# A DLRM tower on eight cores: n2's bias added by VectorE with the tangent in place, pair rows copied ahead of low parts, registers loaded in n1

**Trace summary.** The page is one execution under the profiler, slowest core; times in us unless marked ns, Lnnn a source line. Parts: engine busy times, 40 slices in busy tenths (PEclk is TensorE's granted clock), DMA queues, the critical chain, the costliest instruction groups (busy, mean ns, idle before and its releaser), DMA issues.

```text
span 169.8 us, 2331 instructions; the slowest of 8 cores (167.6 to 169.8 us)
## 1 busy us (share of the span) xinstructions
PE 162.3 (96%) x859; PEld 138.9 (82%) x859; DVE 120.4 (71%) x159; ACT 97.6 (57%) x117; POOL 26.4 (16%) x21
## 2 busy tenths in 40 slices
PE   6958999999999999999999999999999999999983
PEld 5838999998888888888888888888888888888982
DVE  4462488772667875965668996888975699999721
ACT  3341677627836547446476975675442597778430
POOL 2500187000404014253130500000000000000000
PEclk9997899999999999999999999999999999999999
DMA  6889999999998998764658799999999767993000
GB/s 116 253 221 249 304 318 327 339 321 312 345 291 258 279 341 297 232 206 132 229 150 211 177 250 342 335 327 308 360 347 337 219 228 243 300 315 142 2 4 0
DMA packets 13010, 42.31 MB, mean 249 GB/s; under 512 B 2607, under 2 KB 2735, under 8 KB 12998
## 3 DMA queue, kind: packets, MB, share of 16 engines
q1 hardware_dynamic: 10694, 37.96, 69.6%
q0 software_dynamic: 2304, 4.20, 10.6%
HBM read 46.34 MB, written 0.00 MB: 273 GB/s over the span
## 4 chain that ended last, share of the span: by engine, by line
PE 90%; DMA 5%; issue 1%; DVE 1%; POOL 1%; ACT 0%; POOLq 0%; DVEq 0%
PE acc_ps L481 23%; PE acc_ps L479 23%; PE acc_ps L480 23%; PE fill_ps L361 6%; PE acc_ps L399 4%; PE acc_ps L398 4%; PE acc_ps L397 4%; DMA rows<-tables,lists 4%; DMA num_sb<-numbers 1%; PE acc_ps L367 1%; POOL rows L312 1%; PE acc_ps L473 1%; PE acc_ps L415 1%; PE acc_ps L394 0%; PE acc_ps L395 0%
## 5 line engine op out<-in xcount | busy, mean ns | idle before, releaser
L673 DVE TENSOR_TENSOR wsp<-wraw,wsp 128x1024 fp32r<-128x1024 f32 x69 | 83.2, 1223 | 24.3 <-ACT wsp L497 20.6
L497 ACT ACTIVATE wsp<-wraw 128x1024 fp32r<-128x1024 f32 x69 | 72.3, 1058 | 35.6 <-PE acc_ps L481 22.1
L479 PE MATMUL acc_ps<-wsp,X 128*128 128x512 f32 (+1 forms) x178 | 69.3, 389 | 0.0
L481 PE MATMUL acc_ps<-wsp,X 128*128 128x512 f32 (+1 forms) x178 | 67.6, 380 | 0.0
L480 PE MATMUL acc_ps<-wsp,X 128*128 128x512 f32 (+1 forms) x178 | 67.5, 379 | 0.0
L481 PEld LDWEIGHTS acc_ps<-wsp,X 128*128 128x128 f32 x178 | 33.5, 188 | 6.4
L480 PEld LDWEIGHTS acc_ps<-wsp,X 128*128 128x128 f32 x178 | 33.6, 189 | 5.9
L479 PEld LDWEIGHTS acc_ps<-wsp,X 128*128 128x128 f32 x178 | 33.5, 188 | 5.8
L312 POOL DMA_INDIRECT rem<-tables,lists x8 | 15.5, 1933 | 50.7 <-DMA rem<-tables,lists 35.8
L512 ACT ACTIVATE X<-fill_ps 128x512 fp32r<-128x512 f32 (+1 forms) x22 | 12.4, 567 | 18.4 <-PE fill_ps L361 18.4
L690 DVE TENSOR_TENSOR X<-fill_ps,X 128x512 fp32r<-128x512 f32 (+1 forms) x19 | 12.5, 661 | 9.0 <-ACT X L512 8.8
(11 more groups left out here) (77 smaller groups left out, 64.3 us busy)
## 6 DMA issues: line engine op xcount, KB each, us to landing
wraw<-units SPq DMA_DIRECT2D x69, 512.0 KB, 7.4
late<-late_bias SPq DMA_DIRECT2D x1, 640.0 KB, 8.2
and_bias<-and_bias_row SPq DMA_DIRECT2D x1, 512.0 KB, 8.0
pair<-dense SPq DMA_DIRECT2D x1, 324.0 KB
staged<-bias_rows SPq DMA_DIRECT2D x1, 141.1 KB
rows<-tables,lists POOLq DMA_INDIRECT x8, 10.9
rem<-tables,lists POOLq DMA_INDIRECT x8, 7.5
ident<-ident_in SPq DMA_DIRECT2D x1, 68.0 KB
```

The lines of the kernel that those rows point to most:

```text
L479: pe.matmul(ps, xhi, whi, start=not begun[r], stop=False)
L481: mm = pe.matmul(ps, xhi, wlo, start=False, stop=end)
L497: act.activation(wsp[:, u % SPLIT, 0, :], wraw[:, u % RAW, :], ACT.Copy).then_inc(w_hi, 1)
L673: dve.tensor_tensor(wsp[:, u % SPLIT, 1, :], wraw[:, u % RAW, :], wsp[:, u % SPLIT, 0, :].bitcast(f32), ALU.subtract).then_inc(w_split, 1)
```

**Old kernel.**

- median of 3 runs: 171.08 us (170.71 to 177.84)
- profiled execution: 171.75 us; span of its slowest core 169.8 us
- TensorE matmul busy: 162.3 us, 96% of the span, 859 matmuls
- TensorE's share of the chain that ended last: 90%
- TensorE weight loads busy: 138.9 us, 82%
- VectorE busy: 120.4 us, 71%
- ScalarE busy: 97.6 us, 57%
- DMA: 42.31 MB, mean 249 GB/s
- longest wait of TensorE named in its waits: 1.6 us, in the last stages

**Task.**

```python
e = stack([tbl_f[ids[:, f]] for f in range(8)], axis=1)        # (1024, 8, 1024)
x_not = take(e, not_idx, axis=1)                               # fields 2 and 3
t = tanh(relu(x_not @ Wn1 + bn1) @ Wn2 + bn2)                  # n1, then n2
iv = e.at[:, not_idx, :].set(t)

def pair_fuse(pairs, W1, b1, W2, b2):
    v = concatenate([take(iv, pairs[:, 0], axis=1), take(iv, pairs[:, 1], axis=1)], axis=-1)
    return relu(v @ W1 + b1) @ W2 + b2

and_out = pair_fuse([[0, 1], [2, 3]], Wa1, ba1, Wa2, ba2)      # a1, then part of z
or_out = pair_fuse([[4, 5]], Wo1, bo1, Wo2, bo2)               # o1, then part of z
z = (and_out.sum(1) + or_out.sum(1) + einsum("bfh,f->bh", iv, remaining)) / count
h = relu(concatenate([z, dense_ctx], 1) @ W_top1 + b_top1)     # t1
h = relu(h @ W_top2 + b_top2)                                  # t2
y = h @ W_top3
```

**Patch.** The bias matmuls of n2 go. n2's bias is broadcast from DRAM into a 128x1024 tile ahead of load 8; VectorE adds it to the sums and writes them to `rows`, and ScalarE takes the tangent there in place. The tile is later loaded again with a1's bias, behind a wait for n2's last add. At both ends of n2 the copies into the pair rows stand directly behind the adds, and the low parts that stood there, one of them from a unit earlier, stand behind the copies. The registers with the rows' numbers are loaded two units earlier, within n1. The transfers of late, dense and a1's bias change their order.

```diff
@@ -71,15 +71,15 @@
-BIAS_ROW = {"n2": 0, "z": 2}
+BIAS_ROW = {"z": 2}
 BIASES = 4
 BIAS_AT = 1
 LATE_BIAS = {"o1": 0}
 LATE_W3 = 2 * COLS
 LATE_COLS = LATE_W3 + T2
-LATE_AT = AT["o1", 0] + 2
-DENSE_IN_AT = LATE_AT + 2
-AND_BIAS_AT = AT["o1", 0]
+LATE_AT = AT["o1", 0] + 6
+DENSE_IN_AT = AT["o1", 0]
+AND_BIAS_AT = AT["o1", 0] + 4
 WARM_UPS = 28
 BIAS_IN = 6
 BLO = 64
@@ -132,7 +132,7 @@
 COUNT_AT = AT["n1", 1] + 2
 PAIRS_FROM = 2
 UNPAIRED_AT = AT["n1", 1]
-SOURCES_AT = AT["n1", 1] + 3
+SOURCES_AT = AT["n1", 1] + 1
 UNPAIRED_FROM = AT["n2", 0] + 4
@@ -146,7 +146,10 @@
 def low_splits_after(unit):
     o1_end, z_end = AT["a1", 1] - 1, AT["t1", 0] - 1
-    later = {o1_end - 1: [], o1_end: [o1_end + SPLIT - 1, o1_end + SPLIT],
+    n2_ends = [AT["n2", 1] - 1, AT["a1", 0] - 1]
+    later = {n2_ends[0] - 1: [], n2_ends[0]: [n2_ends[0] + SPLIT - 1, n2_ends[0] + SPLIT],
+             n2_ends[1] - 1: [], n2_ends[1]: [n2_ends[1] + SPLIT - 1, n2_ends[1] + SPLIT],
+             o1_end - 1: [], o1_end: [o1_end + SPLIT - 1, o1_end + SPLIT],
              z_end - 1: [], z_end: [UNITS - 2], z_end + 1: [UNITS - 1]}
     return later.get(unit, splits_after(unit))
@@ -164,7 +167,7 @@
 def read_by_act(stage):
-    return STAGES[stage][0] in TURNED + ("n2", "t1")
+    return STAGES[stage][0] in TURNED + ("t1",)
 def read_count(stage, result):
@@ -179,7 +182,7 @@
     return None
-def tower(nc, tables, units, bias_rows, and_bias_row, late_bias, dense, numbers, ident_in, y_dram):
+def tower(nc, tables, units, bias_rows, n2_bias_row, and_bias_row, late_bias, dense, numbers, ident_in, y_dram):
     f32, f32r, i32 = mybir.dt.float32, mybir.dt.float32r, mybir.dt.int32
     ALU, ACT, AX = mybir.AluOpType, mybir.ActivationFunctionType, mybir.AxisListType
     ctx = ExitStack()
@@ -198,7 +201,7 @@
         staged = sb("staged", [P, STAGED, COLS])
         pair = sb("pair", [P, ANDS, COLS])
         bias_sp = sb("bias_sp", [BSTACK, COLS + PICK], f32r)
-        and_bias = sb("and_bias", [P, H])
+        row_bias = sb("row_bias", [P, H])
         late = sb("late", [P, LATE_COLS])
         dense_sp = sb("dense_sp", [DSTACK, DCOLS], f32r)
         ident = sb("ident", [P, P + len(TURNED) * KC])
@@ -247,6 +250,7 @@
         act_read, dve_read = sem("act_read"), sem("dve_read")
         and_ready, placed = sem("and_ready"), sem("placed")
         and_bias_in, and_relu = sem("and_bias_in"), sem("and_relu")
+        n2_bias_in, nots_turned = sem("n2_bias_in"), sem("nots_turned")
         turned_hi, turned_lo = sem("turned_hi"), sem("turned_lo")
         y_cleared, y_ready, y_turned, y_out = sem("y_cleared"), sem("y_ready"), sem("y_turned"), sem("y_out")
@@ -289,11 +293,14 @@
                 load(u)
                 if u == 3:
                     sp.dma_start(bias_raw, bias_rows).then_inc(bias_in, 16)
+            sp.dma_start(row_bias[:, :], n2_bias_row.to_broadcast([P, H])).then_inc(n2_bias_in, 16)
             for u in range(RAW, UNITS):
                 if u == LATE_AT:
                     sp.dma_start(late[:, :], late_bias.to_broadcast([P, LATE_COLS])).then_inc(late_in, 16)
                 if u == AND_BIAS_AT:
-                    sp.dma_start(and_bias[:, :], and_bias_row.to_broadcast([P, H])).then_inc(and_bias_in, 16)
+
+                    sp.wait_ge(dve_read, 2 * NOTS)
+                    sp.dma_start(row_bias[:, :], and_bias_row.to_broadcast([P, H])).then_inc(and_bias_in, 16)
                 if u == DENSE_IN_AT:
                     sp.dma_start(dense_raw, dense).then_inc(dense_in, 16)
@@ -537,8 +544,9 @@
                 c = STAGES[i][1]
-                act.wait_ge(unit_done, u + 1)
-                act.activation(nots[:, r, c * COLS:(c + 1) * COLS], bank(i, r)[:, :], ACT.Tanh).then_inc(act_read, 1)
+                wait_read(act, i, r)
+                half = nots[:, r, c * COLS:(c + 1) * COLS]
+                act.activation(half, half, ACT.Tanh).then_inc(nots_turned, 1)
             split_w(0)
             split_w(1)
@@ -695,6 +703,11 @@
                 half = slice(c * COLS, (c + 1) * COLS)
                 dve.wait_ge(unit_done, u + 1)
+                if name == "n2":
+
+                    dve.wait_ge(n2_bias_in, 16)
+                    dve.tensor_tensor(nots[:, r, half], bank(i, r)[:, :], row_bias[:, half], ALU.add).then_inc(dve_read, 1)
+                    return
                 if name == "a1":
                     dve.wait_ge(and_bias_in, 16)
@@ -702,7 +715,7 @@
                         dve.wait_ge(fill_done, SUM_FILLS[0] + 1)
                     else:
                         dve.wait_ge(dense_split, 1)
-                    dve.tensor_tensor(pair[:, r, :], bank(i, r)[:, :], and_bias[:, half], ALU.add).then_inc(dve_read, 1)
+                    dve.tensor_tensor(pair[:, r, :], bank(i, r)[:, :], row_bias[:, half], ALU.add).then_inc(dve_read, 1)
                     return
                 if name == "z":
@@ -735,7 +748,7 @@
                     if FILLS[n].k0 == c * FB:
                         dve.wait_ge(row_in[slot], 16)
-                        wait_read(dve, STAGE_NO["n2", c], NOTS - 1)
+                        dve.wait_ge(nots_turned, NOTS * (c + 1))
                         dve.tensor_copy(rows[:, slot:slot + 1, half],
                                         rows[:, bass.ds(come_from[slot], 1), half]).then_inc(placed, 1)
@@ -787,13 +800,15 @@
                     if (u, part) in EARLY:
                         split_w(EARLY[u, part])
                 for i, r in WHOLE.get(u, ()):
-                    if STAGES[i][0] in ("a1", "o1", "z"):
+                    if STAGES[i][0] in ("n2", "a1", "o1", "z"):
                         read_result(u, i, r)
                 if u == UNPAIRED_AT:
                     unpaired_rows()
                 for i, r in WHOLE.get(u, ()):
                     if STAGES[i][0] == "n1":
                         split_turned(i, r)
+                if u in PLACE_AT:
+                    place(PLACE_AT[u])
                 for later in low_splits_after(u):
                     split_w(later)
                 if u in PAIRS_AT:
@@ -806,8 +821,6 @@
                     come_from = {s: dve.value_load(lists[0:1, L_FROM + s:L_FROM + s + 1], min_val=0, max_val=SLOTS - 1)
                                  for s in range(NOTS, SLOTS)}
-                if u in PLACE_AT:
-                    place(PLACE_AT[u])
                 if u == NOTS_LEFT_AT:
                     add_nots_left()
                 if u == DENSE_AT:
@@ kernel @@
+        "n2_bias_row": a["L0_rec_bn2"].reshape(1, H), "and_bias_row": a["L0_rec_ba1"].reshape(1, H), "late_bias": late_bias, "ident_in": ident_in,
...
```

More of the change, by code:

```diff
@@ L861 @@
         "tables": np.concatenate([a[f"tbl_{f}"] for f in range(F)]), "units": units, "bias_rows": bias_rows,
-        "and_bias_row": a["L0_rec_ba1"].reshape(1, H), "late_bias": late_bias, "ident_in": ident_in,
+        "n2_bias_row": a["L0_rec_bn2"].reshape(1, H), "and_bias_row": a["L0_rec_ba1"].reshape(1, H), "late_bias": late_bias, "ident_in": ident_in,
     }
@@ L879 @@
     args = [nc.dram_tensor(name, feeds[0][name].shape, mybir.dt.from_np(feeds[0][name].dtype), kind="ExternalInput").ap()
-            for name in ("tables", "units", "bias_rows", "and_bias_row", "late_bias", "dense", "numbers", "ident_in")]
+            for name in ("tables", "units", "bias_rows", "n2_bias_row", "and_bias_row", "late_bias", "dense", "numbers", "ident_in")]
     y = nc.dram_tensor("y", (P, 1), mybir.dt.float32, kind="ExternalOutput").ap()
```

**Effect.** New time over old: 1.0186, so slower.

| | before | changed |
|---|---|---|
| median | 171.29 us (6 runs) | 175.76 us (6 runs) |
| range | 170.71 to 177.84 | 173.89 to 188.15 |
| ratio to before | | 1.0186, 95% interval 1.0134 to 1.0239 |
| profiled execution, span of its slowest core | 171.75, 169.8 us | 173.89, 172.0 us |

The change makes the kernel slower, by 1.9%; the interval reaches to both sides of 2%. The forecast was 170.2 us, 0.5% less than the 171.08 us that it started from. (The ratio leaves disturbed runs out, the medians don't.)

The account below looks back on a forecast made before the run. The prediction took TensorE to bound the kernel (busy 96% of the span, 90% of the chain of waits). With VectorE's adds and the transfer hidden, 171.08 - 0.94 = 170.14 us, given as 170.2, range 169.5 to 171.3.

Parts of the forecast that it names:

- The transfer is covered: n2's bias broadcast, 512 KB near 12 us: about 1.7 us of transfers at 300 GB/s, while weights of units 8 to 10 come several microseconds early.
- The register load moves into VectorE's idle time: Loading the registers earlier, within n1, was claimed to fall into VectorE's idle time; no size was given.
- The strongest way to slower: Both ends of n2: deferred and fills' low parts collide on VectorE, TensorE waits 1 to 2 us each; 173 us, slower-by-over-2% chance 0.04.
- Four bias matmuls at 0.235 us give 0.94 us: Two bias matmuls ahead of each half of n2 leave TensorE; claimed to be on the path, saving 0.94 us.

**Why the prediction was wrong.**

The main cause of the slowdown is the added transfer: 512 KB, the broadcast of n2's bias ahead of load 8. It stands in a stretch in which the DMA engines are busy all the time. With the transfer alone taken out of the changed kernel (n2's bias then missing from the sums) the ratio to the kernel before was 0.9987 (0.9923 to 1.005), where the changed kernel on the same chip had 1.0199 (1.0141 to 1.0258). With the transfer alone added to the kernel before, the ratio was 1.0123 (1.0079 to 1.0168).

**The transfer is covered, as weights come several microseconds early: wrong, and the step that failed.** It was priced at 1.7 us of the DMA engines' time and then set against the moment at which TensorE uses each unit. But the next to need the weights are ScalarE and VectorE, which take their lists in order. On the slowest core of the changed kernel ScalarE split the weights of units 8 to 10 from 34.73, 36.15 and 37.95 us, where that core of before was through with all three at 32.6. VectorE waited 4.36 us for the first, and so came late to the low parts of n1's last results, which stand behind these weights' low parts and, in the changed kernel, behind a load of registers. TensorE waited 2.52 us for those and a little later issued matmuls every 0.42 us, the lower of its two clock levels (1.2 GHz instead of 2.4), for 3.4 us; the granted clock over 44 to 52 us was 0.79, which cost 1.7 us more. The page titled "TensorE: Matmul & The Clock Gate" of the Trainium skill (section "HAM oscillation — how this bites in real kernels") describes such a fall of the clock behind waits for DMA; the trace agrees that the clock falls behind a wait, though TensorE's wait here, of 2.52 us, was for VectorE, which the late weights had held up.

The kernel before had shown that nothing was to spare. On its slowest core the DMA share was 1.00 from 20 to 36 us and 0.97 from 36 to 52 us, at 326 and 308 GB/s, and ScalarE already waited 1.24 us for unit 10's weights. The page "HBM Reference" of the Trainium skill (section "Specifications (TRN2)") gives about 358 GB/s to each core when both of a pair stream. The traces do not show this as a ceiling for a single core: between 20 and 52 us, in stretches of 8 us with a DMA share of 0.97 or more, cores of the two kernels moved 249 to 365 GB/s.

The price of 1.7 us was too low as well. With the transfer alone added to the kernel before, unit 8's weights were split 3.0 us later on average over the eight cores, and over 20 to 36 us each core moved 295 to 315 GB/s where it had moved 317 to 328, at a DMA share of 0.98 to 1.01 in both. In the changed kernel the loss was also uneven: over 20 to 28 us core 0 moved 249 GB/s and core 7 269, while cores 1 and 6 moved 361 and 357 (297 to 327 on all eight in the kernel before). Cores 0 and 7 became slow, cores 1 and 6 did not. What makes the rate fall, and fall unevenly, stays open.

**The register load moves into VectorE's idle time: wrong in the changed kernel, but not the main cause.** On the slowest core it took 3.00 us of issue, right ahead of the low parts that TensorE waited for: with the weights late there was no idle time left. With the registers loaded behind n1's results again, the wait at n2's start fell to 0.5 us or less, and waits of up to 2.1 us came for the copies at n2's first end; the ratio was 1.012 (1.0034 to 1.0206). With the transfer gone as well it was 1.0003 (0.9958 to 1.0047), the same as with the early load.

**The strongest way to slower was seen in the wrong place.** The prediction feared that low parts held back by the copies would make TensorE wait at both ends of n2. On the slowest core the copies began 2.2 us behind the start of the adds (2.5 was forecast), and TensorE never waited there. With the low parts put back ahead of the copies the ratio was 1.0248 (1.0168 to 1.0328). With this, the register load and a later bias transfer together it was 1.0141 (1.002 to 1.0262).

**Four bias matmuls at 0.235 us give 0.94 us: the price was right, and the gain did not reach the end.** TensorE's share of the chain of waits, 90%, was taken as leave to subtract. With the four matmuls left out of the kernel before and nothing put in their place, the ratio was 1.0003 (0.9955 to 1.0051), where 0.94 us would have given 0.9945, just outside. The quickest core of a run did gain: 167.0 us on average, against 167.6 in the kernel before on the same chip. But the time is that of the slowest core, and in the profile of that run three of eight cores waited 2.4 to 3.2 us for the sum of the two pairs, which VectorE writes. That they waited because TensorE was quicker is argued and not shown, as the only profile of the kernel before is from another chip and has no such wait. Nor was the slowest core of that profile limited by TensorE's work alone: it waited 2.1 us for gathered rows, and its granted clock was 0.79 over 12 to 20 us.

What stays open: the transfer cost 1.2% in the kernel before and 2.1% (1.0199 against 0.9987) in the changed one; the intervals are too wide to say that the two differ. The rest of the change has an effect of its own that was not isolated. The last of the eight gathers into `rem`, which run one after another, was issued at 93.9 to 96.7 us in the kernel before and at 101.6 to 110.9 us in the changed kernel without the added transfer, and in its twelve runs the slowest core took up to 175.3 us (up to 172.4 in 23 runs of the kernel before). The new order of three later transfers (dense, the late biases, a1's bias) is a possible cause; no run puts it back alone.

**What to carry to other kernels.**

Where the DMA share stands at 1.0, as here, price a transfer not by its bytes but by how much later everything behind it in the queue lands; set this against the first engine that needs the data in its own order, not against the last use. Before removing work from the engine that leads the chain, see whether the slowest of the cores has that engine as its limit, and look at all cores, not only at the page's one. An experiment that takes the bytes away and leaves the instructions around them (here a memset in place of a load) tells a transfer's cost from the cost of that code. Where the time is that of the slowest of several cores, one profile is one draw: compare the spans of all cores over all runs before explaining one of them.

**What the runs showed of the hardware that was not expected.**

- The rate of a core's DMA engines fell while their busy share did not: 295 to 315 GB/s over 20 to 36 us with the 512 KB broadcast added to the kernel before, 317 to 328 without it, at a share of 0.98 to 1.01. In the changed kernel core 0 moved 249 GB/s and core 1 361 over the same 8 us.
- Eight gathers that run one after another ended late by very different amounts. The last was issued at 93.9 to 96.7 us on the cores of the kernel before, and at 119.9 us on the slowest core of the changed kernel's second profile, where VectorE then stood still for 10.96 us. Without the added transfer it was still 101.6 to 110.9 us.
- Six loads of registers left VectorE idle for 2.6 us in the kernel before, for 3.00 us in the changed one, and for 3.23 us in the run without the transfer, each on one core.
